# A one-element memset ahead of each two-input instruction on VectorE, in a DLRM tower with a pairwise interaction layer

**Profiler page.** One profiled execution on the slowest core, in us unless ns is written; L12 is line 12 of the kernel. 1 busy time (PEld: TensorE's weight loads), 2 busy tenths in 40 slices (PEclk: granted clock), 3 DMA queues, 4 the chain that ended last, 5 costly groups with the idle time before them and its releaser, 6 DMA issues.

```text
span 188.6 us, 3486 instructions
## 1 busy us (share of the span) xinstructions
PE 155.3 (82%) x1274; PEld 149.7 (79%) x1274; DVE 106.7 (57%) x357; ACT 96.7 (51%) x218; POOL 118.4 (63%) x111
## 2 busy tenths in 40 slices
PE   6699995439999993259999961999999529999995
PEld 6599983349999993159999960999999419999983
DVE  1782899599980595588009928940396479200010
ACT  2189989916979011117992111379901206995011
POOL 5877778887887788777777877777788710000000
PEclk9999998556999999958999999589999997999999
DMA  6950000000000000110010001010000000000000
GB/s 144 388 181 16 14 14 7 14 7 16 7 10 14 16 10 10 12 16 12 12 17 14 7 10 16 12 12 14 14 7 8 12 7 0 0 0 2 0 3 0
DMA packets 5342, 5.08 MB, mean 27 GB/s; under 512 B 2353, under 2 KB 4529, under 8 KB 5330
## 3 DMA queue, kind: packets, MB, share of 16 engines
q0 software_dynamic: 3360, 1.72, 6.1%
q1 hardware_dynamic: 1906, 3.15, 4.8%
q10 hardware_dynamic: 64, 0.07, 0.1%
HBM read 4.93 MB, written 0.00 MB: 26 GB/s over the span
## 4 chain that ended last, share of the span: by engine, by line
POOL 61%; issue 17%; PE 16%; DMA 3%; POOLq 1%; DVE 1%; ACT 1%; DVEq 0%
POOL emb L277 61%; PE tri_ps L606 7%; PE z_ps L618 5%; DMA emb<-in_tbl,idx 1%; DMA idx<-in_ids 1%; PE h_ps L648 1%; PE tri_ps L648 1%; POOLq L107 1%; PE h_ps L666 1%; PE tri_ps L666 0%; PE h_ps L628 0%; DVE diag L239 0%; PE y_ps L676 0%; PE h_ps L623 0%; ACT h_sb L793 0%
## 5 line engine op out<-in xcount | busy, mean ns | idle before, releaser
L277 POOL DMA_INDIRECT emb<-in_tbl,idx x104 | 117.0, 1125 | 32.3 <-issue 31.4
L606 PE MATMUL tri_ps<-diag,pairs 128*112 128x108 f32 (+1 forms) x512 | 57.8, 282 | 11.8 <-DVE diag L239 11.8
L606 PEld LDWEIGHTS tri_ps<-diag,pairs 128*112 128x112 f32 (+1 forms) x512 | 57.3, 197 | 12.6 <-issue 12.6
L756 ACT COPY triples<-tri_ps 112x352 f32<-112x352 f32 (+1 forms) x64 | 49.7, 849 | 23.2 <-PE tri_ps L606 23.0
L338 DVE TENSOR_TENSOR pairs<-emb_t 128x384 f32<-128x384 f32 (+13 forms) x108 | 49.6, 615 | 0.1
L618 PE MATMUL z_ps<-triples,fold 106*128 106x128 f32 (+1 forms) x352 | 40.0, 275 | 0.0
L618 PEld LDWEIGHTS z_ps<-triples,fold 106*128 106x128 f32 (+1 forms) x352 | 39.6, 192 | 0.0
L364 DVE STREAM_TRANSPOSE emb_t<-emb 128x448 f32<-128x448 f32 (+2 forms) x12 | 5.6, 466 | 40.9 <-DMA emb<-in_tbl,idx 40.9
L239 DVE COPY diag<-emb_t 32x288 f32<-32x288 f32 (+2 forms) x42 | 16.7, 398 | 0.7
L772 ACT ACTIVATE z_sb<-z_ps,b2x 128x128 f32<-128x128 f32 x4 | 1.5, 368 | 26.4 <-PE z_ps L618 26.4
L505 DVE TENSOR_SCALAR h_sb<-tri_ps,vec_sb 128x128 f32<-128x128 f32 x2 | 0.6, 346 | 21.8 <-PE tri_ps L648 21.8
(11 more groups left out here) (95 smaller groups left out, 125.1 us busy)
## 6 DMA issues: line engine op xcount, KB each, us to landing
emb<-in_tbl,idx POOLq DMA_INDIRECT x104, 2.4
wt_sb<-in_W_top SPq DMA_DIRECT2D x2, 512.0 KB, 8.1
w_sb<-in_L_rec_W SPq DMA_DIRECT2D x1, 768.0 KB, 5.7
w_sb<-in_L_rec_W SPq DMA_DIRECT2D x1, 576.0 KB, 6.7
w_sb<-in_L_rec_W SPq DMA_DIRECT2D x1, 338.0 KB, 4.3
w_sb<-in_L_rec_W SPq DMA_DIRECT2D x1, 320.0 KB, 7.3
idx<-in_ids SPq DMA_DIRECT2D x1, 52.0 KB, 2.3
dense_sb<-in_dense_ctx ACTq DMA_DIRECT2D x1, 32.0 KB, 2.2
```

Source lines behind the costliest of these rows:

```text
L277: nc.gpsimd.indirect_dma_start(out=emb[:, t % 2, col:col + EMB], out_offset=None, in_=tables[f], in_offset=bass.IndirectOffsetOnAxis(ap=id ...
L606: last = nc.tensor.matmul(tri_ps[0:ROWS[t], run % BANKS, q * width:(q + 1) * width], pairs[:, s, START[t]:START[t + 1]], diag[:, s, :, :]. ...
L756: nc.scalar.copy(dst[:, r * PER_BANK:(r + 1) * PER_BANK, :, :], tri_ps[0:ROWS[t], run % BANKS, 0:PER_BANK * GROUPS * THIRD].rearrange("p ( ...
```

**Starting point.**

- time, median of 3 runs: 190.97 us (190.38 to 193.04)
- time of the profiled execution: 190.4 us
- its span: 188.6 us
- TensorE busy: 155.3 us (82%)
- VectorE busy: 106.7 us (57%), 357 instructions
- ScalarE busy: 96.7 us (51%)
- GpSimd busy: 118.4 us (63%), 111 instructions
- share of GpSimd's gathers (L277) in the chain that ended last: 61%
- mean granted TensorE clock: 0.919

**Task.**

```python
e = stack([tbl_f[ids[:, f]] for f in range(26)], axis=1)      # 512 x 26 x 32
x1 = einsum('bik,bjk,hij->bhk', e, e, W1) + b1                # h = 128
x2 = einsum('bik,bjk,hij->bhk', x1, e, W2) + b2
z = concatenate([x1, x2], axis=1).sum(axis=-1)                # 512 x 256
h = concatenate([z, dense_ctx], axis=1)
h = maximum(h @ W_top1 + b_top1, 0)
h = maximum(h @ W_top2 + b_top2, 0)
y = h @ W_top3
```

**Change tried.** A new function issues a VectorE memset of one element per partition, each time at a new column of a new tile `apart` that nothing reads. It is called ahead of every pair product (35 per tile, 140 in all) and every fold addition (104 in all). Everything else stays.

```diff
+import itertools
...
+APART = 512
...
+        apart = sb("apart", [P, APART])
...
+            apart_at = itertools.count()
+
+            def let_pool_read():
+
+                at = next(apart_at)
+                nc.vector.memset(apart[:, at:at + 1], 0.0)
+
...
                 for j in js:
                     at, i = pairs_with(j)
                     n_i = min(j, FIELDS - 1) + 1 - i
+                    let_pool_read()
                     last = nc.vector.tensor_tensor(
                         rows_of(at, n_i), emb_t[:, i:i + n_i, :],
                         emb_t[:, j:j + 1, :].broadcast_to([P, n_i, SLOTS]), ALU.mult)
...
                 for j in range(BASE):
                     row = at + pairs_with(j)[0]
+                    let_pool_read()
                     nc.vector.tensor_tensor(rows_of(row, j + 1), emb_t[:, 0:j + 1, :],
...
                 for j in range(SPLIT, MID_STOP):
                     row, n_i = at + pairs_with(j)[0], j + 1 - SPLIT
+                    let_pool_read()
                     nc.vector.tensor_tensor(rows_of(row, n_i), emb_t[:, SPLIT:j + 1, :],
...
                 dst = fold_t[t][:, cols, at + rows.start - i:at + rows.stop - i]
+                let_pool_read()
                 return nc.vector.tensor_tensor(dst, dst, source, ALU.add)
...
                     dst = fold_t[HIGH][:, MID_STOP:c2 + 1, at + l - SPLIT]
+                    let_pool_read()
                     nc.vector.tensor_tensor(dst, dst, fold_t[HIGH][:, l, at + MIDDLE:at + c2 + 1 - SPLIT], ALU.add)
...
                             dst = fold_t[HIGH][:, MID_STOP:FIELDS, row]
+                            let_pool_read()
                             last = nc.vector.tensor_tensor(dst, dst, middle[:, l, c, :], ALU.add)
```

**Outcome.** The edit saved 6.9% of the run time.

The changed kernel takes 178.93 us (median of 4 runs, 177.31 to 182.20), against 191.51 us for the kernel before. The ratio is 0.931, with a 95% interval of 0.920 to 0.942. Ratios in this document are of the means of the fast runs, without such as the one of 182.20 us, which was in a slower state, while medians are of all runs. The memsets stand ahead of 244 of VectorE's 276 two-input instructions; 29 that prepare W1 at the start and 3 sums in the tower have none. The profiled execution took 179.2 us, with a span of 177.4 us where it was 188.6.

The account below looks back on a forecast made before the run. The prediction took TensorE's work (179.3 us) and the gathers (179.6 us) as two limits that meet, added 1.5 us for a span of 181 us, then 2.4 us of time over span: 183.5 us, range 179 to 190.

Parts of the forecast that it names:

- Half of the gathers' excess over an undisturbed one goes, about 9 us: GpSimd's 104 gathers: of 18.2 us beyond 0.95 us each, half was estimated to go, about 9 us by the last gather.
- a gather is let in only where VectorE's two-input chain breaks: Gathers under VectorE work: a memset, having no input, breaks the chain; a gather then waits for one instruction's rest only.
- The memsets delay the set-up by 2.5 us: First tile's last 18 products and 23 additions: 41 memsets at 0.06 us delay their end and TensorE's transposes by about 2.5 us.
- Two limits that meet at 179.3 and 179.6 us, and 1.5 us for their meeting: End of the span: TensorE's work and the gathers give nearly equal limits, so 1.5 us was added, making 181 us.
- TensorE limit: TensorE's four tiles: span 188.6 us, less 11.8 us of waits, plus 2.5 us of memset delay, gives 179.3 us.
- gather limit: Last tile: products start at 145.8 instead of 154.77, and the 33.8 us behind them end at 179.6 us.
- the 11.8 us of waits: TensorE's three waits for the tiles' diagonals, 11.8 us in all, were taken off the span.
- the last tile's start: TensorE's last tile: its products were to start 9 us earlier, at 145.8 instead of 154.77.
- its tail: From the start of the last tile's products to the end: taken as 33.8 us.
- Time over span: Whole kernel: the median time was taken to exceed the span by 2.4 us, giving 183.5 us.
- The other side: Memset does not let GpSimd in, or makes VectorE drain about 0.2 us each: about 192 us; chance of slower 0.08.

**Why the direction was right and the time fell below the range.**

The prediction was 183.5 us, with a range of 179 to 190; the measured time is 178.93 us.

**The main cause.** VectorE's two-input instructions hold back the gathers that GpSimd issues one after another, and with a short instruction between them the gathers get in sooner. In the kernel before, the 29 gathers that met no VectorE instruction took 0.95 us on average; 18 that met only instructions with one input or none took 0.98 us, 1.32 at most; the 57 that met a two-input one took 1.26 us, 3.94 at most. With a memset ahead of 244 of these two-input instructions the gathers' busy time fell from 117.0 to 106.9 us, TensorE's last tile started 10.26 us earlier, and the span fell by 11.2 us. That the gain comes through the gathers alone is shown by a pair of kernels in which tiles 1 to 3 have no gathers: 172.07 us without the memsets, 172.11 us with them. This equality is a balance: about 0.9 us come from the first tile's gathers, which stay, and about 0.3 us per later tile go to the memsets.

**Half of the gathers' excess over an undisturbed one goes, about 9 us.** Right: it fell from 18.7 to 8.6 us, and the last gather ends 10.1 us earlier. The Trainium skill, in the page SBUF — State Buffer, section Who interferes with whom, states that a VectorE instruction with two SBUF inputs contends with a GpSimd instruction that reads SBUF. This case agrees: single gathers under additions and products take 3.13 to 3.94 us instead of 0.945. The section also says that such an instruction did not stall a DMA in an earlier probe. The gathers here, which take their indices from SBUF, were stalled by it, and the measurement decides.

**Why the memset helps.** The prediction said that a gather is let in only where VectorE's two-input chain breaks, that a memset breaks it because it has no input, and that a gather then waits for the rest of one instruction only. The first part was too narrow and the last did not hold throughout. With a one-element two-input addition in the memset's place, the stretch also fell, from 18.7 to 11.1 us; with a one-input copy to 7.0 us; with the memset to 8.6 us. So a short further instruction, of any of these kinds, is most of the effect, and those without a second input did better, by one profiled execution of each. Whether it is the further instruction end or the pause that a tiny instruction leaves in the reading was not told apart.

Nor does a memset always let a gather in. Before the change, the four gathers of more than 1.85 us under additions ended 0.82 to 0.84 us after the run of additions broke off: for a semaphore (at 31.75 and 50.96 us), for a transpose (40.49) or because it was over (53.54). After the change one of 2.60 us is left, and it ended 0.82 us after such a stop for a semaphore too, at 50.95, past five memsets. Under products one of 3.94 us had waited through the ends of three products, while others got in at the next. Why a gather gets in at some instruction ends and not at others stays open.

**The memsets delay the set-up by 2.5 us.** This step failed. For 41 memsets in the last part of the set-up the prediction took 0.06 us each, from the 68 ns of a small memset, as if busy times added up. From VectorE's last transpose of the first tile to the last of the 23 additions behind it, the work takes 13.50 us instead of 13.12: 0.4 us, not 2.5. It begins 0.3 us earlier, thanks to the gathers, and TensorE's transposes behind it start at 53.69 us instead of 53.60. The memsets run inside the records of their neighbours, so their 59 ns of busy time is not their price.

**Two limits that meet at 179.3 and 179.6 us, and 1.5 us for their meeting.** This failed with it. The prediction set a TensorE limit of 179.3 us of span beside a gather limit of 179.6, and added 1.5 us because they meet. TensorE's own limit lies far lower: with no gathers to wait for after the first tile, the span is 169.9 us, with memsets and without. The sum took only the 11.8 us of waits off it and then put 2.5 us on for the memsets, but with the waits the slow clock goes too, which the sum put at nothing: the later tiles' products took 14.54, 15.39 and 14.13 us behind their waits, and 12.79, 12.81 and 12.80 us without any, 5.7 us less. In the last tile before, after a wait of 3.57 us, the granted clock averaged 0.74 over the first 6.5 us of products, a mix of the 1.2 and 2.4 GHz levels; after the change, with a wait of 1.26 us, it was 1.00. So one limit was left, the gathers, and nothing had to be added.

**The sum, term by term.** Predicted span 181, measured 177.4. Of the 3.6 us, about 1.5 us are the addition for the meeting limits, 1.3 us the last tile's start (10.26 us earlier rather than 9), and 0.9 us its tail, 32.9 us instead of 33.8, as the products ran at the full clock. Time over span was 1.8 us instead of 2.4 (the 2.4 set the median against the span of a faster execution, whose own difference was 1.8 us), and the median is 0.3 us below the profiled execution: 0.9 us more, which together make nearly all of the 4.6 us between forecast and result.

**The other side.** By the prediction, a memset that lets nothing in, or that makes VectorE drain at about 0.2 us each, would have given 192 us. Neither occurred, and no run shows a drain of 0.2 us. A spacer with a price does exist, though: with a one-input copy in the memset's place the set-up's transposes start 4.7 us later than with the memset, the gathers no longer lie in the chain that ended last, and the kernel takes 179.36 us although its gathers are stretched least.

**What to carry to other kernels.**

Where GpSimd issues gathers on the critical path, compare the length of one under VectorE work with one in a quiet stretch: the excess (here 18.7 of 117.0 us) is the most that VectorE can give back. One-element memsets between its two-input instructions gave back 10.1 us of it here. Price such an insertion by the distance between instruction starts, not by busy time, and when a wait of TensorE goes away, look for the slower clock behind it as well. To prove that a gain flows through one chain, take that chain away with and without the change, and look in both traces at what of it is left.

**What the runs showed of the hardware that was not expected.**

- 244 one-element memsets have 14.3 us of busy time, but cost 0.4 us in 13 us of set-up and about 0.3 us in a tile that waits for no gathers. One-element additions put among the first additions made a step of 0.07 us each. TensorE's transposes behind the set-up moved by 0.1 us with memsets, 4.8 us with copies and 5.9 us with additions.
- A gather can be passed over at several instruction ends in a row: with memsets ahead of additions alone, one waited 3.98 us under products. Under additions, the five gathers of more than 1.85 us in the kernels before and after all ended 0.82 to 0.84 us after the run of additions broke off. With memsets ahead of products no gather under products took more than 1.44 us, in two kernels; between additions the memset failed at times (gathers of 2.60 and 3.32 us).
- A wait of TensorE cost more than its length here. Before the change, three waits of 11.8 us in all went with granted clocks of 0.68, 0.56 and 0.74 in the first 6.5 to 7 us of the products behind them, and these products took 5.7 us more in all than the same products without gathers to wait for. After the change one such wait is left, of 2.90 us: the clock behind it was 0.57 and the products took 15.25 us.
